# Cross-attention of a fused transformer block: short matmul groups in three places per pair, turned probabilities in two banks, heads in spare score columns

### What is the reference?

```python
def _L0_xattn_ref(x_query, x_kv, Wq, Wk, Wv, Wo):   # 64 batches, 32 queries, 257 keys, 16 heads of 32
    q = (x_query @ Wq.T).reshape(B, T_q, h, d).transpose(0, 2, 1, 3)
    k = (x_kv @ Wk.T).reshape(B, T_k, h, d).transpose(0, 2, 1, 3)
    v = (x_kv @ Wv.T).reshape(B, T_k, h, d).transpose(0, 2, 1, 3)
    q = _rope(q, T_q)
    k = _rope(k, T_k)
    attn = jnp.einsum('bhqd,bhkd->bhqk', q, k) * SCALE
    attn = jax.nn.softmax(attn, axis=-1)
    out = jnp.einsum('bhqk,bhkd->bhqd', attn, v)
    out = out.transpose(0, 2, 1, 3).reshape(B, T_q, DIM)
    return out @ Wo.T
...
    x = x + _L0_xattn_ref(_layernorm(x, axis=-1), ctx_1024, ...)
    x = x + _L0_attn_ref(...)
    x = x + _L0_ffn_ref(...)
```

### What does the change do?

The seven places of a pair (scores 0, scores 1, turn, turn, attend with turn, turn, attend) become three: attend of the previous pair's second batch with scores 0; scores 1 with all eight transposes of batch 0; attend of batch 0 with all eight transposes of batch 1. The turned probabilities get two banks instead of one. The bank of the heads goes away, and the heads lie in the last 128 columns of each score bank. The heads of a pair are scaled one phase later, by VectorE after the next scores are in. In even phases the split of the heads follows: ScalarE rounds them (`heads_split`) after the first exponentials, and VectorE forms the remainder (`heads_rest`) before its first key tile. The output projection moves from slot 1 to slot 5, and adding it to x moves to the end of VectorE's phase.

```diff
-    turned = pb("turned_b", [P, 2, 2, P])
-    heads = pb("heads_b", [P, RG, 4, TQ])
+    heads = scores[:, :, 512 - 4 * TQ:512].rearrange("p r (b q) -> p r b q", q=TQ)
+    turned = pb("turned_b", [P, RG, 2, P])
...
                 act.wait_ge(t_done, 4 * p + 2 * b + half + 1)
                 if b or not isinstance(p, int) or p > 0:
                     act.wait_ge(pv_done, 2 * p + b)
-                act.activation(probs_t[:, 2 * half:2 * half + 2, :, :], turned[:, :, :, :], ACT.Copy).then_inc(pt_ready, 1)
+                rows = slice(2 * half, 2 * half + 2)
+                act.activation(probs_t[:, rows, :, :], turned[:, rows, :, :], ACT.Copy).then_inc(pt_ready, 1)
+
+            def heads_split(v):
+                act.wait_ge(heads_ready, 2 * v + 2)
+                act.activation(heads_hi[:, :, :], heads_t[:, :, :], ACT.Copy).then_inc(heads_hi_ready, 1)
 
             for r in range(2):
                 for k in range(KT):
@@ -488,25 +493,24 @@
             def phase(p, par, projects, splits, u, first=False):
                 value_out(p, 3, par)
                 exps(p, 0)
+                if par == 0 and not first:
+                    heads_split(u - 1)
                 if splits:
                     for k in range(KT):
                         split_hi(p + 2, k, par, u + 2)
-                exps(p, 1)
                 probs_out(p, 0, 0)
                 probs_out(p, 0, 1)
+                exps(p, 1)
                 if projects:
                     value_out(p + 1, 0, 1 - par)
+                    value_out(p + 1, 1, 1 - par)
                 probs_out(p, 1, 0)
-                if projects:
-                    value_out(p + 1, 1, 1 - par)
                 probs_out(p, 1, 1)
                 if projects:
                     value_out(p + 1, 2, 1 - par)
-                if par:
-                    act.wait_ge(heads_ready, p + 1)
-                    act.activation(heads_hi[:, :, :], heads_t[:, :, :], ACT.Copy).then_inc(heads_hi_ready, 1)
 
             phases(act, phase)
+            heads_split(PAIRS // 2 - 1)
...
-            def turn(p, b, half):
-                if half == 0 and b == 0:
-                    pe.wait_ge(exp_done, 2 * p + 1)
-                    if not isinstance(p, int) or p > 0:
-                        pe.wait_ge(pt_ready, 4 * p)
-                elif half == 0:
-                    pe.wait_ge(exp_done, 2 * p + 2)
-                    pe.wait_ge(pt_ready, 4 * p + 2)
-                else:
-                    pe.wait_ge(pt_ready, 4 * p + 2 * b + 1)
-                for r in range(2):
+            def turn(p, b):
+                pe.wait_ge(exp_done, 2 * p + b + 1)
+                if b or not isinstance(p, int) or p > 0:
+                    pe.wait_ge(pt_ready, 4 * p + 2 * b)
+                for r in range(RG):
                     for c in range(2):
-                        mm = pe.transpose(turned[:, r, c, :], probs[b][:, 2 * half + r, c * P:(c + 1) * P], ident[:, :])
-                mm.then_inc(t_done, 1)
+                        mm = pe.transpose(turned[:, r, c, :], probs[b][:, r, c * P:(c + 1) * P], ident[:, :])
+                    if r % 2:
+                        mm.then_inc(t_done, 1)
 
             def attend(p, b, par):
                 if b == 0:
@@ -567,21 +566,22 @@
                     if not isinstance(p, int) or p >= 2:
                         pe.wait_ge(main_ready, p - 1)
                 pe.wait_ge(pt_ready, 4 * p + 2 * b + 2)
+                pe.wait_ge(exp_done, 2 * p + 2)
                 for r in range(RG):
                     for c in range(2):
                         for t in range(KT):
                             cols = slice(r * P + t * X_HEAD, r * P + (t + 1) * X_HEAD)
-                            mm = pe.matmul(heads[t * X_HEAD:(t + 1) * X_HEAD, r, 2 * par + b, :], values[par][:, 2 * b + c, cols],
-                                           probs_t[:, r, c, t * TQ:(t + 1) * TQ], start=(c == 0), stop=(c == 1),
+                            mm = pe.matmul(heads[t * X_HEAD:(t + 1) * X_HEAD, r, 2 * par + b, :],
+                                           values[par][:, 2 * b + c, cols], probs_t[:, r, c, t * TQ:(t + 1) * TQ], start=(c == 0), stop=(c == 1),
                                            tile_position=(0, t * TQ))
                 mm.then_inc(pv_done, 1)
 
-            def output(v):
+            def output(v, turned_read):
 
                 pe.wait_ge(heads_hi_ready, v + 1)
                 pe.wait_ge(heads_lo_ready, v + 1)
-                pe.wait_ge(pt_ready, 8 * v + 8)
-                three_pass(pe, turned[:, :, :, :].rearrange("p a b q -> p (a b q)"),
+                pe.wait_ge(pt_ready, turned_read)
+                three_pass(pe, turned[:, 0:2, :, :].rearrange("p a b q -> p (a b q)"),
                            [((heads_hi[:, k, :], heads_lo[:, k, :]), (wo[0][:, k, :], wo[1][:, k, :])) for k in range(KT)])\
                     .then_inc(wo_done, 1)
 
...
             def phase(p, par, projects, splits, u, first=False):
+                if par or not first:
+                    attend(p - 1, 1, 1 - par)
                 score(p, 0, par, u + 1)
                 for slot in range(8):
-                    if slot == 1 and par == 0 and not first:
-                        output(u - 1)
-                    if slot == 2:
+                    if slot == 3:
                         score(p, 1, par, u + 1)
-                    if slot == 3:
+                        turn(p, 0)
+                    if slot == 5 and par == 0 and not first:
+                        output(u - 1, 4 * p + 2)
+                    if slot == 6:
                         if par == 0 and not first:
                             pe.wait_ge(x_added, u)
-                        turn(p, 0, 0)
-                    if slot == 4:
-                        turn(p, 0, 1)
-                    if slot == 5:
                         attend(p, 0, par)
-                        turn(p, 1, 0)
-                    if slot == 6:
-                        turn(p, 1, 1)
-                    if slot == 7:
-                        attend(p, 1, par)
+                        turn(p, 1)
                     if projects:
                         project(p + 1, slot, 1 - par)
 
             phases(pe, phase)
-            output(PAIRS // 2 - 1)
+            attend(PAIRS - 1, 1, 1)
+            output(PAIRS // 2 - 1, 4 * PAIRS)
...
-            def heads_out(p, par):
+            def heads_scaled(p, par):
                 dve.wait_ge(pv_done, 2 * p + 2)
                 dve.wait_ge(last_ready, 3 * p + 3)
-                dve.tensor_tensor(heads_main[:, :, :, :], heads[:, :, 2 * par:2 * par + 2, :], inv_t[:, :, :, :], ALU.mult)\
+                dve.tensor_tensor(heads_main[:, :, :, :], heads[:, :, 2 * par:2 * par + 2, :],
+                                  inv_t[:, :, :, :], ALU.mult)\
                     .then_inc(main_ready, 1)
+
+            def heads_out(p, par):
                 dve.wait_ge(main_ready, p + 1)
                 dve.tensor_tensor(heads_t[:, :, par * 2 * TQ:(par + 1) * 2 * TQ],
                                   heads_main[:, :, :, :].rearrange("p r b q -> p r (b q)"),
                                   last_part[:, :, :, :].rearrange("p r b q -> p r (b q)"), ALU.add).then_inc(heads_ready, 1)
 
+            def heads_rest(v):
+                dve.wait_ge(heads_hi_ready, v + 1)
+                dve.tensor_tensor(heads_lo[:, :, :], heads_t[:, :, :], f32(heads_hi[:, :, :]), ALU.subtract)\
+                    .then_inc(heads_lo_ready, 1)
+
...
             def phase(p, par, projects, splits, u, first=False):
+                if par or not first:
+                    dve.wait_ge(s_done, 2 * p + 1)
+                    heads_scaled(p - 1, 1 - par)
                 row_maximum(p, 0)
+                if par or not first:
+                    heads_out(p - 1, 1 - par)
+                if par == 0 and not first:
+                    heads_rest(u - 1)
                 if projects:
-                    key_tile(p + 1, 0, 1 - par)
-                    if par == 0 and not first:
-                        add_output(u - 1)
-                    key_tile(p + 1, 1, 1 - par)
+                    for t in range(3):
+                        key_tile(p + 1, t, 1 - par)
                 row_maximum(p, 1)
                 if projects:
-                    key_tile(p + 1, 2, 1 - par)
                     key_tile(p + 1, 3, 1 - par)
                     key_sum(p + 1, 3, 1 - par)
                 last_rows(p)
-                heads_out(p, par)
-                if par:
-                    dve.wait_ge(heads_hi_ready, u + 1)
-                    dve.tensor_tensor(heads_lo[:, :, :], heads_t[:, :, :], f32(heads_hi[:, :, :]), ALU.subtract)\
-                        .then_inc(heads_lo_ready, 1)
+                if par == 0 and not first:
+                    add_output(u - 1)
 
             phases(dve, phase)
+            heads_scaled(PAIRS - 1, 1)
+            heads_out(PAIRS - 1, 1)
```

(3 more changed lines are left out.)

### Where does the old version spend its time?

How to read it: one execution, slowest core, us unless ns; L and a number is a source line. 1 busy time by engine, 2 the same in 40 slices (tenths; PEclk the granted TensorE clock), 3 DMA queues, 4 the chain that set the end, 5 groups by cost and what they waited for, 6 DMA issues and landing times. The chain is left out here.

```text
span 2878.3 us, 51566 instructions
## 1 busy us (share of the span) xinstructions
PE 2685.0 (93%) x21176; PEld 2150.5 (75%) x21176; DVE 1227.8 (43%) x2263; ACT 857.9 (30%) x1811; POOL 842.5 (29%) x573
## 2 busy tenths in 40 slices
PE   4899999999999966999999999985989999998999
PEld 3777777777777745888888888873767787777887
DVE  5355555555555544233222232236533444432333
ACT  2143333333333323333333333322112222221110
POOL 3634343434343400101101110103533333323222
PEclk9899999999999977999999999997989999999999
DMA  4211111111111010000000000003532333222002
GB/s 167 77 34 34 49 33 49 33 49 33 49 33 49 20 59 30 23 9 31 23 9 31 23 28 12 1 1 132 192 128 94 125 117 117 102 88 74 29 0 88
DMA packets 71289, 163.65 MB, mean 57 GB/s; under 512 B 21632, under 2 KB 22144, under 8 KB 64000
## 3 DMA queue, kind: packets, MB, share of 16 engines
q1 hardware_dynamic: 61440, 106.23, 11.1%
q0 software_dynamic: 9728, 55.58, 5.6%
HBM read 138.73 MB, written 23.07 MB: 56 GB/s over the span
## 5 line engine op out<-in xcount | busy, mean ns | idle before, releaser
L443 POOL TENSOR_TENSOR sin_b<-sin_b,sin_k 128x512 f32<-128x512 f32 x128 | 199.0, 1555 | 526.0 <-DVE sin_b L636 526.0
L891 POOL TENSOR_TENSOR c_rms_inv<-c_mean_sq,neg_half 128x4 f32<-128x4 f32 x32 | 32.3, 1010 | 757.8 <-DVE c_mean_sq L1093 757.8
L77 PE MATMUL proj_c<-x_t_hi,w_qk_hi 128*128 128x512 f32 x512 | 209.2, 409 | 18.6 <-issue 11.7
L77 PE MATMUL proj_b<-ctx_hi,wk_hi 128*128 128x512 f32 x512 | 211.2, 413 | 9.9 <-DVE ctx_lo L621 9.9
L77 PE MATMUL proj_b<-wv_hi,ctx_hi 128*128 128x512 f32 x512 | 212.4, 415 | 0.0
L919 ACT ACTIVATE qk<-proj_c 128x512 f32<-128x512 f32 x128 | 76.6, 598 | 433.0 <-PE proj_c L77 433.0
L77 PE MATMUL proj_c<-x_t_lo,w_qk_hi 128*128 128x512 f32 x512 | 202.3, 395 | 0.0
L77 PE MATMUL proj_c<-x_t_hi,w_qk_lo 128*128 128x512 f32 x512 | 201.8, 394 | 0.0
L77 PE MATMUL proj_b<-ctx_hi,wk_lo 128*128 128x512 f32 x512 | 201.3, 393 | 0.0
L77 PE MATMUL proj_b<-ctx_lo,wk_hi 128*128 128x512 f32 x512 | 200.5, 392 | 0.0
L77 PE MATMUL proj_b<-wv_hi,ctx_lo 128*128 128x512 f32 x512 | 200.4, 391 | 0.0
(11 more groups left out here) (251 smaller groups left out, 6576.5 us busy)
## 6 DMA issues: line engine op xcount, KB each, us to landing
ctx_raw<-in_ctx_main_dram SPq DMA_DIRECT2D x32, 1024.0 KB, 5.6
w_qk_raw<-in_w_qk_dram SPq DMA_DIRECT2D x8, 1024.0 KB, 4.8
w_raw<-in_w_dram SPq DMA_DIRECT2D x8, 1024.0 KB, 4.8
idle_w<-in_w_dram SPq DMA_DIRECT2D x32, 256.0 KB, 3.6
rows_now<-xn_slots_dram SPq DMA_DIRECT2D x5, 1024.0 KB, 5.7
out_slots_dram<-rows_now SPq DMA_DIRECT2D x5, 1024.0 KB, 4.3
x_res<-in_x_dram SPq DMA_DIRECT2D x4, 1024.0 KB, 12.4
queries_dram<-queries SPq DMA_DIRECT2D x16, 256.0 KB, 2.0
```

Source lines behind the costliest of these rows:

```text
L77: mm = pe.matmul(out, a, b, start=start and n == 0, stop=stop and n == len(passes) - 1)
L443: gp.tensor_tensor(part, part, sin_k[:, 0:TKM].unsqueeze(1).broadcast_to([P, 2, TKM]), ALU.mult)\
L891: gp.tensor_tensor(rms_inv[:, :], mean_sq[:, :], neg_half[:, :], ALU.pow).then_inc(rms_ready, 1)
```

### How long did it take before?

| What | Value |
| --- | --- |
| Runs | 2877.03, 2878.32, 2874.89 us; median 2877.03 us |
| Profiled execution: its own time, its span | 2880.28 us, 2878.3 us |
| TensorE matmul busy, whole span | 2685.0 us (93%) |
| 165 to 600 us (inside the cross-attention): TensorE / VectorE / ScalarE / GpSimd busy | 435.00 / 239.84 / 165.27 / 182.11 us of 435 us, granted clock 1.00 |
| One odd pair on TensorE, from its first score matmul to that of the next pair | 582.54 to 609.76 us |
| Lone attend: last projection matmul before it, its own start, the two projection matmuls after it, the next | start at 605.78, 606.10, 606.79, 607.13, 607.36 us |
| Scores that open a pair: their start, the next two projection matmuls | 609.76, 610.40, 610.74 us |
| Attend directly followed by a turn: last projection matmul, attend, turn, next two projection matmuls | 598.54, 598.86, 599.57, 599.97, 600.28 us |
| Heads scaled by VectorE (`heads_main`), median of one | 424 ns |
| Idle of TensorE, 100 to 1100 us, before a turn / a score / the output / an attend, in total | 3.7 / 3.7 / 2.4 / 1.5 us |

### Faster or slower?

The kernel needs nearly the same time, 0.41% more.

| Kernel | Median (runs) | Ratio to before, 95% interval |
| --- | --- | --- |
| Before | 2876.79 us (6) | |
| After | 2888.89 us (6, 2888.10 to 2890.53) | 1.0041, 1.0028 to 1.0054 |

The change costs 12.1 us, 0.4%. The kernel after that is profiled took 2888.1 us, span 2886.3 us. From the first score matmul to the start of the last addition to x the cross-attention took 910.0 us before (154.8 to 1064.8) and 921.2 us after (155.1 to 1076.3): 11.2 us of the loss lie there. TensorE's granted clock is 1.00 (2.4 GHz) from 160 to 1040 us in both, so no clock explains it.

The account below looks back on a forecast made before the run. The prediction took TensorE to set the time, so only what it issues and any new wait count. From 2877 us it took off 13 us for fewer places and added 16 us of waiting: 2880 us, range 2869 to 2889.

Parts of the forecast that it names:

- 13 us saved by fewer places: TensorE's loop: places where projections stop and start fall from seven to three per pair, saving 0.42 us, 13 us over 32 pairs.
- 16 us lost to a new wait: Slot 2 of every even pair but the first: TensorE waits 1.1 us with the restart, in 15 pairs, 16 us.
- no difference beyond 0.2%: Whole kernel: time after the change within 0.2% of before, chance 0.43.
- slower by 0.4%: Whole kernel: the forecast's case was slower by over 0.2%, chance 0.34.
- 7.2 us from the start of the scores to the read of key tile 0: Even pairs: score's end, scaling heads 0.36, exponentials 3.28, split 0.60, rest 0.69, cos part and shuffle 1.37: 7.2 us.
- 6.2 us until TensorE needs it: Even pairs: TensorE reaches slot 2, which needs key tile 0 read, after 0.65 + 0.34 + 23 x 0.23 = 6.2 us.
- 1.1 was forecast: Slot 2 in 15 even pairs: TensorE waits about 1.0 us for the key tile, 1.1 us with the restart.
- 0.90: Even pairs, VectorE: the score's end is seen 0.90 us after its start; scaling the heads then adds 0.36 us.
- 3 x 0.09 + 0.20 = 0.47 us, less about 0.05 us ... so 0.42 us per pair, 13 us: TensorE: three lone turns and one lone attend disappear, less switching inside the new places: 13 us over 32 pairs.
- 0.09 us of switching: TensorE, lone four transposes between projections: 0.55 us beside their 0.35, against two ordinary 0.23 us steps, is 0.09 us switching.

### Why was the prediction right in direction and mechanism and wrong in the size of the saving?

The prediction was that the change costs about as much as it brings: 13 us saved by fewer places, 16 us lost to a new wait, 2880 us. The kernel takes 2888.89 us, 12.1 us more than before. That it fell inside the range of 2869 to 2889 is luck: it is 0.11 us from the end, and single runs reached 2890.53. The likeliest case given, no difference beyond 0.2%, was wrong, and slower by 0.4% (interval 0.28 to 0.54%) came true.

**The main cause is VectorE's new order: the remainder of the heads stands ahead of key tile 0, and TensorE waits for that tile in 15 of the 32 pairs.** The remainder (`heads_rest`) is what rounding leaves of the heads; TensorE projects the next pair's keys and values in eight slots of twelve matmuls, and slot 2 may start only when key tile 0 has been read. With that one operation moved behind key tile 0 and all else kept, the kernel took 2868.91 us instead of 2888.89: 20.0 us less, of which 1.1 us is a difference between the two series of runs (the kernel before measured 2875.73 us in the second, 2876.79 in the first), and 0.23% less than before (ratio 0.9977, interval 0.9966 to 0.9989). In the trace the cross-attention grew shorter by 18.7 us, and the fifteen waits were gone.

**The wait was foreseen, and nearly its size.** The prediction counted 7.2 us from the start of the scores to the read of key tile 0, and 6.2 us until TensorE needs it (its terms, 0.65 + 0.34 + 23 x 0.23, make 6.28, which would give about 15 us and not 16). The trace after has 7.33 us (616.53 to 623.86) and, in most even pairs, 1.22 us with the slow second step behind the wait (steps of 1.34 and 0.34 us instead of two of 0.23), where 1.1 was forecast: 18.2 us over the fifteen instead of 16. The chain was longer mainly because the scaling of the heads started 1.11 us after the scores' start, not 0.90.

**The step that failed is the saving: "3 x 0.09 + 0.20 = 0.47 us, less about 0.05 us ... so 0.42 us per pair, 13 us".** In an odd pair, where nothing new waits, the joined places save 0.30 us (27.22 to 26.92 us). Two errors. First, a lone group of four transposes looked like 0.35 us of work with 0.09 us of switching beside it. Together these are 0.44 us, four times 0.11, and eight in one group take 0.85 us with another 0.08 behind them, 0.93 in all: the 0.09 was the transposes' own time and stays when they are joined. What a place of its own costs is smaller, and lies mostly in the projections behind it: behind a lone four, the ten steps after the first take 0.232 us in the mean, where undisturbed ones take 0.227. With each eight split into two fours again, an odd pair took 27.04 us instead of 26.92: 0.06 us a place. Second, scores directly behind an attend start 0.82 to 0.93 us after the attend's start, where a projection behind a lone attend started after 0.69. With the two in the other order, scores first, the projection still started 0.83 to 0.84 us after the attend; why the contact of the two costs this is open.

**Even pairs gave the rest back.** With the remainder behind key tile 0 and so the wait gone, an odd and an even pair together take 56.92 us, against 57.22 before: 0.30 us in two pairs, so the even pair saves next to nothing. Its scores start 0.09 to 0.11 us later behind the attend than an odd pair's, and its attend at slot 6 starts 0.47 us after the projection before it instead of 0.32. That attend waits for the output's addition to x, here in the kernel after:

```profile
638.93 0.68 DVE L688 TENSOR_TENSOR x_res<-turned_b,x_res 128x512 f32 x1
```

It ends at 639.61 us, 0.13 us ahead of the attend at 639.74. In the kernel with the eights split again the addition ends 0.47 us ahead of the attend and the 0.15 us are gone, which fits this cause; no run moved the addition alone. From the first scores to those of the last pair, the loop took 885.5 us before and 880.2 us with the remainder behind key tile 0: the joined places are worth 5.2 us, not 13.

**One thing was left out: the end.** The last pair has no projections to hide behind, and two banks of turned probabilities let all eight transposes run before ScalarE has copied the first four. From its first scores to the start of the last addition to x it took 24.5 us before and 21.7 us after, 2.8 us less; that the second bank is the cause is read from the traces, not tried. The loop of the kernel after took 899.6 us, 19.3 us more than with the remainder moved; the steps at the fifteen waits are 18.2 us of it. The sum is 19.3 - 5.2 - 2.8 = 11.3 us, against 11.2 us in the traces and 12.1 us in the medians.

### What carries over to other kernels?

When work is moved to an in-order engine that is half idle, look at what stands behind it in that engine's order: 0.69 us of work that first waits for another engine cost about 1.2 us of TensorE in each of 15 rounds, and moving that one operation down gave back 19 to 20 us. Count the idle wait ahead of the moved operation, not only its busy time.

Before calling the edges of a short matmul group "switching", price the group joined: part of a short group's own time shows only in the step of the long matmul behind it. Four places taken away saved, in the clean pairs, 0.30 us where their edges seemed to add up to 0.47.

### What did the runs show of the hardware?

Transposes of 128x128 float32 blocks started 0.109 us apart in a row of eight, each with a weight load of its own, at granted clock 1.00. The Trainium skill, in "TensorE: Matmul & The Clock Gate", section "LDWEIGHTS (loading the stationary operand)", gives a weight load as columns / 1.2 in ns, for 128 columns an estimate of 107 ns. The trace agrees with that figure, 109 ns a transpose; that the load is what sets the step, no run here shows.

A lone four between projections seems cheaper, 0.35 us. Its last transpose started at 592.74 us and the projection behind it at 592.77, 0.03 us later and not 0.11; but that projection's own step was 0.31 us instead of 0.23. The missing 0.08 us was paid one step later.

The remainder of the heads took 0.69 us on VectorE in the kernels before and after, and 1.50 us in the mean when it stood behind key tile 0, where GpSimd ran its sine product. GpSimd and VectorE in that run:

```profile
611.18 1.29 POOL L443 TENSOR_TENSOR sin_b<-sin_b,sin_k 128x512 f32<-128x512 f32 x1 [9.90 <-DVE sin_b L632]
611.40 1.62 DVE L682 TENSOR_TENSOR heads_lo<-heads_t,heads_hi 128x512 fp32r<-128x512 f32 x1 [0.25 <-ACT heads_hi L485]
```

In the kernel with the next scores also moved ahead of the attend, the remainder began first, and then it was GpSimd's product that took longer, 1.71 us instead of 1.29:

```profile
610.80 0.69 DVE L682 TENSOR_TENSOR heads_lo<-heads_t,heads_hi 128x512 fp32r<-128x512 f32 x1
610.93 1.71 POOL L443 TENSOR_TENSOR sin_b<-sin_b,sin_k 128x512 f32<-128x512 f32 x1 [9.82 <-DVE sin_b L632]
```

In the first pair of rows VectorE's operation began inside GpSimd's record and ended at 613.02, 0.55 us behind its end. The Trainium skill, in "SBUF — State Buffer", section "Who interferes with whom", says that a VectorE instruction with two SBUF inputs contends with a GpSimd instruction that reads SBUF, and that the order of issue decides which of the two blocks. The traces agree: the remainder has two SBUF inputs, and whichever of the two began second took longer. It cost TensorE nothing here: no wait for a key tile came up in either run.
